# Row normalisation moved from GpSimd to VectorE and ScalarE in a four-layer kernel, with the first weight splits, transposes and half sums reordered

**Profiler page.** One profiled execution on the slowest core, in us unless ns is written; L12 is line 12 of the kernel. 1 busy time (PEld: TensorE's weight loads), 2 busy tenths in 40 slices (PEclk: granted clock), 3 DMA queues, 4 the chain that ended last, 5 costly groups with the idle time before them and its releaser, 6 DMA issues.

```text
span 1572.4 us, 28739 instructions
## 1 busy us (share of the span) xinstructions
PE 1491.6 (95%) x11536; PEld 1278.4 (81%) x11536; DVE 953.7 (61%) x1973; ACT 589.8 (38%) x1424; POOL 596.5 (38%) x482
## 2 busy tenths in 40 slices
PE   5899999999999987999799999999999999999986
PEld 4688888888888866887588988888899888888963
DVE  5666566666666666666745555565555546555587
ACT  2222132222213214442345444443544444443556
POOL 5644363544435415552253222231313222231248
PEclk8999999999999998999899999999999999999998
DMA  6011010101102003220111011010101101020201
GB/s 192 27 41 41 28 59 23 55 28 41 41 28 68 3 18 88 66 75 20 41 28 41 28 28 42 28 41 1 45 24 34 35 28 42 7 62 2 81 1 54
DMA packets 84301, 64.44 MB, mean 41 GB/s; under 512 B 7280, under 2 KB 71024, under 8 KB 84176
## 3 DMA queue, kind: packets, MB, share of 16 engines
q1 hardware_dynamic: 83600, 62.47, 13.6%
q10 hardware_dynamic: 576, 0.20, 0.1%
HBM read 60.56 MB, written 2.10 MB: 40 GB/s over the span
## 4 chain that ended last, share of the span: by engine, by line
PE 45%; DVE 2%; POOL 1%; ACT 1%; issue 1%; POOLq 0%
PE att_proj L70 33%; PE att_att L781 4%; PE att_sco L739 4%; PE att_att L756 2%; PE att_proj L703 1%; POOL att_probs_t L217 1%; PE att_sco L718 1%; PE att_proj L444 1%; PE att_sco L426 0%; DVE ffn_y L453 0%; DVE ffn_top L411 0%; ACT ffn_y L418 0%; ACT ffn_y L382 0%; ACT att_probs L1198 0%; DVE stats L366 0%
## 5 line engine op out<-in xcount | busy, mean ns | idle before, releaser
L144 POOL TENSOR_TENSOR att_w_lo<-w_raw,att_w_hi 128x512 fp32r<-128x512 f32 x158 | 199.7, 1290 | 168.1 <-ACT att_w_hi L139 168.1
L1355 POOL TENSOR_TENSOR att_probs<-att_probs,att_total 128x512 f32<-128x512 f32 x64 | 82.8, 1294 | 467.9 <-DVE att_total L1005 347.4
L70 PE MATMUL att_proj<-att_w_hi,kv_hi 128*128 128x256 f32 x768 | 222.9, 290 | 10.3 <-DVE kv_lo L243 10.2
L70 PE MATMUL att_proj<-att_w_hi,kv_lo 128*128 128x256 f32 x768 | 217.8, 284 | 0.0
L70 PE MATMUL att_proj<-att_w_lo,kv_hi 128*128 128x256 f32 x768 | 217.5, 283 | 0.0
L70 PE MATMUL att_proj<-att_w_hi,att_o_hi 128*128 128x512 f32 x512 | 206.5, 403 | 6.0 <-issue 3.9
L70 PE MATMUL att_proj<-kv_hi,att_w_hi 128*128 128x512 f32 x512 | 208.9, 408 | 1.5 <-DVE kv_lo L234 1.5
L70 PE MATMUL att_proj<-kv_lo,att_w_hi 128*128 128x512 f32 x512 | 203.0, 396 | 0.0
L70 PE MATMUL att_proj<-kv_hi,att_w_lo 128*128 128x512 f32 x512 | 202.9, 396 | 0.0
L70 PE MATMUL att_proj<-att_w_lo,att_o_hi 128*128 128x512 f32 x512 | 201.6, 394 | 0.0
L70 PE MATMUL att_proj<-att_w_hi,att_o_lo 128*128 128x512 f32 x512 | 201.5, 394 | 0.0
(11 more groups left out here) (167 smaller groups left out, 2893.1 us busy)
## 6 DMA issues: line engine op xcount, KB each, us to landing
w_raw<-in_wq SPq DMA_DIRECT2D x64, 256.0 KB, 2.9
w_raw<-in_wo SPq DMA_DIRECT2D x64, 256.0 KB, 2.8
w_raw<-in_wk SPq DMA_DIRECT2D x16, 256.0 KB, 2.8
w_raw<-in_wv SPq DMA_DIRECT2D x16, 256.0 KB, 3.2
w_raw<-in_gate_t SPq DMA_DIRECT2D x10, 256.0 KB, 2.8
w_raw<-in_up_t SPq DMA_DIRECT2D x10, 256.0 KB, 3.1
w_raw<-in_down_t SPq DMA_DIRECT2D x10, 256.0 KB, 3.0
spare<-in_ctx_t SPq DMA_DIRECT2D x4, 512.0 KB, 5.5
```

What stands on the lines that cost most here:

```text
L70: ins = eng.matmul(out, a, b, start=(first and n == 0), stop=(last and n == 3 * len(terms) - 1))
L144: eng.tensor_tensor(self.lo[:, chunk], self.raw[:, n % RAW_SLOTS], raw(self.hi[:, chunk]), ALU.subtract)\
L1355: eng.tensor_tensor(probs[:, u % 2, 0:n], probs[:, u % 2, 0:n], total[:, u % 2, 0:n].unsqueeze(2).broadcast_to([P, n, KL]), ALU.mult)\
```

**Old kernel.**

| what | value |
|---|---|
| median of 3 runs | 1577.52 us |
| profiled execution, its own time | 1574.44 us |
| span of its trace | 1572.4 us |
| TensorE matmul (PE) busy | 1491.6 us, 95% |
| VectorE (DVE) busy | 953.7 us, 61% |
| ScalarE (ACT) busy | 589.8 us, 38% |
| GpSimd (POOL) busy | 596.5 us, 38% |
| granted TensorE clock, mean | 0.978 |

**Computes.**

```python
x = x + xattn0(layernorm(x), ctx, ctx, mask, wq, wk, wv, wo)   # 32 query heads, 8 key heads of 128, rotary
x = x + int_ffn(layernorm(x), w_gate, w_up, w_down)            # 512 -> 1376 -> 512, silu(gate) * up, truncated to int8
x = x + xattn1(layernorm(x), ctx, Wq, Wk, Wv, Wo, q_w, k_w)    # keys of ctx and x together, rms norm of q and k
x = x + quant_ffn(x)                                           # layernorm, int8 linear, gelu, int8 linear

def layernorm(x, eps=1e-5):
    return (x - mean(x)) / sqrt(var(x) + eps)
```

**Modification.** It moves `normalise` of twenty tiles off GpSimd: tiles 0 to 3 of the first three layers and tiles 4 to 7 of the second attention layer go to VectorE, tiles 4 to 7 of the first attention layer to ScalarE as one activation with bias `-mean * rstd`, which `scale_rows` now finds as well. GpSimd takes the first weight splits instead (two of the feed-forward layer, two of the second attention layer), and holds further splits back until `rows_scaled` tells that the row scales are found. Some `lower_ctx`, weight loads, the statistics of tiles 4 to 7 and the product `qk_norm` change place in their queues. On TensorE, transposes and the half sums of output projections (`project`) move in front of, or between, instructions that wait. In the last layer, `find_scale` runs three tiles ahead of `dequant` where it ran two ahead.

```diff
 scale_rows:
-    rsqrt(chain, eng, st.var[:, some], st.rstd[:, some], st.tmp[:, some]).then_inc(st.rows_scaled, 1)
+    chain.step(rsqrt(chain, eng, st.var[:, some], st.rstd[:, some], st.tmp[:, some]))
+    eng.scalar_tensor_tensor(st.shift[:, some], st.agg[:, some, 0], -1.0, st.rstd[:, some], ALU.mult, ALU.mult)\
+       .then_inc(st.rows_scaled, 1)
 class Intake:
+    def normalise_late(self, eng, t):
+        st, ring = self.st, len(self.xn)
+        eng.wait_ge(st.rows_scaled, HALF * self.stage + t // 4 + 1)
+        need(eng, self.turned, t - ring + 1)
+        eng.activation(self.xn[t % ring], st.x[:, t], ACT.Identity, bias=st.shift[:, t:t + 1], scale=st.rstd[:, t:t + 1])\
+           .then_inc(self.xn_done[t // 4], 1)
 attention, tensor (second layer):
-                for j in range(KVH):
+                for j in range(3):
                     kv_job(0, 0, j)
                 intake.turn(eng, 4)
                 intake.turn(eng, 5)
+                kv_job(0, 0, 3)
                 q_job(0, 0)
+                intake.turn(eng, 6)
+                intake.turn(eng, 7)
                 q_job(0, 1)
                 turn_keys(0, 0)
-                intake.turn(eng, 6)
-                intake.turn(eng, 7)
 attention, tensor (end of the first layer):
-                for p in range(2):
-                    project(g, 0, 3, p)
+                project(g, 0, 3, 0)
                 weigh(u)
-                for t in range(4):
-                    project(g, 1, t, 0)
+                project(g, 0, 3, 1)
+                project(g, 1, 0, 0)
+                project(g, 1, 1, 0)
                 turn(u + 1)
+                project(g, 1, 2, 0)
                 weigh(u + 1)
+                project(g, 1, 3, 0)
 attention, vector (first layer):
-                for t in range(4):
-                    intake.lower_ctx(eng, t)
+                intake.lower_ctx(eng, 0)
+                intake.lower_ctx(eng, 1)
                 for t in range(4):
                     first_stats(t)
                 scale_rows(eng, st, chain, 0, 0)
-                first_stats(4)
-                first_stats(5)
-                for t in range(4):
+                intake.normalise(eng, 0)
+                intake.normalise(eng, 1)
+                intake.normalise(eng, 2)
+                intake.lower_x(eng, 0)
+                intake.normalise(eng, 3)
+                for t in range(1, 4):
                     intake.lower_x(eng, t)
+                for t in range(4, NT):
+                    first_stats(t)
                 eng.wait_ge(tables_landed, 64)
                 for j in range(KVH):
                     take(("kv", 0, 0, j))
-                first_stats(6)
-                first_stats(7)
                 scale_rows(eng, st, chain, 0, 1)
                 take_q(0, 0)
                 take_q(0, 1)
                 take_q(1, 0)
...
 attention, vector (second layer):
-                weights.split_chunk(eng, 0)
-                weights.split_chunk(eng, 1)
-                for t in range(2):
-                    intake.lower_x(eng, t)
-                    intake.lower_ctx(eng, t)
+                intake.normalise(eng, 0)
+                intake.normalise(eng, 1)
+                intake.normalise(eng, 2)
+                intake.lower_x(eng, 0)
+                intake.lower_ctx(eng, 0)
+                intake.normalise(eng, 3)
+                intake.lower_x(eng, 1)
+                intake.lower_ctx(eng, 1)
...
                 scale_rows(eng, st, chain, 2, 1)
+                take(("kv", 0, 0, 0))
+                intake.normalise(eng, 4)
+                intake.normalise(eng, 5)
+                take(("kv", 0, 0, 1))
+                take(("kv", 0, 0, 2))
+                intake.normalise(eng, 6)
                 intake.lower_x(eng, 4)
+                intake.normalise(eng, 7)
...
 last layer, vector:
-            for n in range(4, len(tail.ITEMS) + 2):
+            tail.find_scale(eng, chain, 4)
+            for n in range(5, len(tail.ITEMS) + 3):
                 if n < len(tail.ITEMS):
                     tail.find_scale(eng, chain, n)
-                tail.dequant(eng, n - 2)
+                tail.dequant(eng, n - 3)
 attention, scalar (first layer):
-                round_w(0, C_Q, C_Q + 1)
+                round_w(0, *range(C_Q, C_Q + GROUP))
...
                 copy_keys(0, 0)
+                intake.normalise_late(eng, 4)
+                intake.normalise_late(eng, 5)
                 intake.round_x(eng, 4)
+                intake.normalise_late(eng, 6)
                 intake.round_x(eng, 5)
+                intake.normalise_late(eng, 7)
...
 attention, gpsimd (first layer):
                 split_w(0, C_K, C_V)
-                split_w(0, C_Q, C_Q + 1)
-                for t in range(4):
-                    intake.normalise(eng, t)
+                intake.lower_ctx(eng, 2)
+                intake.lower_ctx(eng, 3)
+                eng.wait_ge(st.rows_scaled, 1)
+                split_w(0, *range(C_Q, C_Q + GROUP))
...
-                intake.normalise(eng, 4)
-                intake.normalise(eng, 5)
...
-                intake.normalise(eng, 6)
-                intake.normalise(eng, 7)
 attention, gpsimd (second layer):
-                for t in range(4):
-                    intake.normalise(eng, t)
+                split_w(0, C_K, C_V)
                 intake.lower_ctx(eng, 2)
                 intake.lower_ctx(eng, 3)
-                eng.wait_ge(w_split, 2)
+                eng.wait_ge(st.rows_scaled, 6)
                 split_w(0, C_Q, C_Q + 1)
                 split_w(0, C_Q + 2, C_Q + 3)
-                intake.normalise(eng, 4)
-                intake.normalise(eng, 5)
                 scale_keys(0, 0)
-                intake.normalise(eng, 6)
-                intake.normalise(eng, 7)
 int_ffn, gpsimd:
-            for t in range(4):
-                intake.normalise(eng, t)
-            split.need(eng, 0, 2)
+            weights.split_chunk(eng, 0, 0, 0, 0, P)
+            weights.split_chunk(eng, 1, 0, 0, 0, P)
+            eng.wait_ge(st.rows_scaled, 4)
             weights.split_chunk(eng, 2, 0, 0, 0, P)
 int_ffn, vector:
-            weights.split_chunk(eng, 0, 0, 0, 0, P)
-            weights.split_chunk(eng, 1, 0, 0, 0, P)
+            for t in range(4):
+                intake.normalise(eng, t)
             for t in range(4):
                 intake.lower_x(eng, t)
 int_ffn, tensor (first chunk):
-                        for t in range(4, 8 * h):
-                            intake.turn(eng, t)
                         eng.wait_ge(intake.x_split, 4 * h + 4)
                     pair_drained.need(eng, c, h + 1 - PAIRS)
                     for i in range(2):
+                        if isinstance(c, int) and c == 0 and h == 0 and i == 1:
+                            for t in range(4, NT):
+                                intake.turn(eng, t)
```

More of the change, by code:

```diff
@@ L638, in _ @@
                     eng.dma_start(st.x[:, t], x_rows[:, t]).then_inc(x_landed[t], 16)
-                weights.load(eng, 2)
-                weights.load(eng, 3)
+                for n in range(2, 6):
+                    weights.load(eng, n)
                 for t in range(4, NT):
                     eng.dma_start(st.x[:, t], x_rows[:, t]).then_inc(x_landed[t], 16)
-                weights.load(eng, 4)
-                weights.load(eng, 5)
             load_ctx(eng, st, late_stage, 1)
@@ L1059, in _ @@
                 take_q(1, 0)
[L1060 to L1067, removed]
+                for t in range(4, NT):
+                    intake.lower_x(eng, t)
                 eng.wait_ge(mask_landed, 32)
             else:
-                weights.split_chunk(eng, 0)
-                weights.split_chunk(eng, 1)
-                for t in range(2):
-                    intake.lower_x(eng, t)
-                    intake.lower_ctx(eng, t)
+                intake.normalise(eng, 0)
[6 more added lines that the diff above has]
+                intake.lower_ctx(eng, 1)
                 intake.lower_x(eng, 2)
@@ L1077, in _ @@
                 scale_rows(eng, st, chain, 2, 1)
-                for j in range(KVH):
-                    take(("kv", 0, 0, j))
+                take(("kv", 0, 0, 0))
[4 more added lines that the diff above has]
+                intake.normalise(eng, 6)
                 intake.lower_x(eng, 4)
+                intake.normalise(eng, 7)
                 intake.lower_x(eng, 5)
+                take(("kv", 0, 0, 3))
                 take_q(0, 0)
-                take_q(0, 1)
                 intake.lower_x(eng, 6)
                 intake.lower_x(eng, 7)
+                take_q(0, 1)
                 take_q(1, 0)
                 q_means(0)
+                q_refine(0)
                 take_q(1, 1)
-                q_refine(0)
             for u in range(UNITS - 2):
@@ L1092, in _ @@
                 scale_scores(u)
+                if rope and u == 0:
+                    take_q(1, 1)
                 take(work[0])
@@ L1108, in _ @@
             if not tail:
```

(41 more changed lines are left out.)

**Forecast.** With TensorE 95% busy, only its idle time and the clock lost around it could be won. Terms 22 - 4 + 2 + 2 = 22 us, 20 kept, gave 1557.5 us, in a range of 1547 to 1569 us.

**Outcome.** The edit saved 1.8% of the run time.

The changed kernel takes 1549.01 us (median of 4 runs, 1546.81 to 1549.63) beside 1576.1 us for the kernel before: 27.1 us less, ratio 0.9823 with a 95% interval of 0.9801 to 0.9844. Run again later it took 1549.4 us, ratio 0.9833 (0.9812 to 0.9853). Both lie in the stated range, near its lower end.

The account below looks back on a forecast made before the run.

Parts of the forecast that it names:

- First four tiles of each layer: Three intakes: four tiles ahead of each layer's first products, 1.53 us less per tile on VectorE, 6.1 us each, 18 in all.
- Second four tiles of the attention layers: Both attention layers' intakes: these tiles also leave GpSimd; TensorE has other work there, so only 4 us more gained.
- 4 us taken off for new waits on VectorE: Stretch from 30 us: VectorE, busy 8.88 of 10 us, gets more to do, so new waits cost 4 us.
- 2 us taken off for later waits: Of the summed 22 us only 20 are kept, since some will be lost in later waits.
- 2 us back from the clock: Shorter waits also shorten TensorE's stretches at a granted clock near 0.57: 2 us back.
- 2 us for the last layer's lookahead and the half sums: Deeper lookahead on the last layer's 13.6 us wait, ScalarE limiting its steady part: 1 us; moved half sums: 1 us.
- The way to a slower time: VectorE, ahead of normalisation and rotary products, holds TensorE longer; sixteen new tiles add 8.7 us: 1586 us; slower, chance 0.04.

**Why the prediction was right in direction and range, and too small in size.**

Main cause: the three intakes no longer wait for GpSimd's normalisation. TensorE's transposes of normalised tiles waited 29.4 us before the change and 14.4 us after it. With the intake of the second attention layer alone put back the kernel took 1560.6 us instead of 1549.4, with that of the first 1557.4 us, with that of the feed-forward layer 1553.4 us: 11.1 + 8.0 + 4.0 = 23.1 us of the 26.2 us that the whole change gave beside them. Finding the scales one tile further ahead in the last layer and the moved half sums, put back together, cost 3.1 us, the rest. An intake was put back whole, so the share of the normalisation itself and that of the moved weight splits are not parted, but for one set of four tiles (below). 20 us had been forecast, and 27.1 us were measured in the first comparison.

In idle time the forecast was near, by luck: its terms without the clock come to 18 us (18 + 4 for the tiles, 2 for the last layer and the half sums, less 4 and 2 for new and later waits), and TensorE's idle time fell by 17.6 us in one trace of the changed kernel and by 19.1 us in the other, but single terms were off both ways. The size was missed in the clock: 2 us were forecast, and the same products took 9.8 and 4.8 us less busy time.

- **First four tiles of each layer, forecast 6.1 us each from 2.07 us a tile on GpSimd against 0.54 us on VectorE: too large.** TensorE's waits for these twelve tiles fell from 22.9 to 13.1 us in the first trace, some 10 us instead of 18. In the first attention layer these tiles do not even stand ahead of the first products, as the forecast had it: products of the context start at 10.2 us of the span, the transposes at 20.2 us. The feed-forward intake gave 4.0 us in all, and in the second attention layer the first product starts 4.1 us earlier. VectorE's tile does not stay at 0.54 us: the median was 1.15 us in the attention layers and up to 1.49 us in the feed-forward layer, beside GpSimd's splits; with GpSimd held until two tiles were normalised, the median in the attention layers was 0.55 us.
- **Second four tiles of the attention layers, forecast 4 us because TensorE has other work there: too small.** TensorE's waits for them, 4.0 and 2.5 us before, are gone after the change (in the first layer these tiles went to ScalarE). With these four tiles alone on GpSimd again in the second attention layer, behind four weight splits, the kernel took 1556.2 us, 6.7 us more: 5.0 us of waits and 1.7 us of products at the low clock behind them. A wait of 2.4 us at that layer's first probabilities, which the sum did not have, is gone too.
- **4 us taken off for new waits on VectorE: too much.** VectorE did rise to 9.50 of 10 us in the stretch in question, but apart from the layers' starts TensorE's waits for single tiles are 0.3 to 1.0 us.
- **2 us taken off for later waits: right.** The first layer's lead of 9.7 us at its first probabilities falls to 6.8 us by the fourth, behind GpSimd's queue, where TensorE's two waits for the first probabilities grew from 3.1 to 6.1 us. With the first two units' probabilities normalised ahead of other work in that queue the kernel took 1543.4 us, 6.0 us less.
- **2 us back from the clock: right in direction, the mis-sized term.** In the second attention layer's intake alone TensorE is busy 5.4 us less with the same 558 products, at a granted clock of 0.95 instead of 0.87. With that intake put back the clock is 0.87 and 0.91 in two traces, and TensorE is busy 58 to 61 us in the stage instead of 55 to 56. How much of it comes back varies: two traces of the changed kernel differ by 5.0 us in busy time. Extra transposes that held the clock at 1.00 in the feed-forward intake gained 1.1 us in all, which is not resolved: there the clock was no lever by itself.
- **2 us for the last layer's lookahead and the half sums: right** (3.1 us, in runs that spread over 5.7 us). The 13.6 us wait of the last layer is still 12.4 us.
- **The way to a slower time, VectorE holding TensorE longer than GpSimd did,** did not come: VectorE's tile, even at 1.6 us, is below GpSimd's 2.07 us, and GpSimd was held still while the row scales were found. Without that hold the kernel took 1552.1 us, 2.7 us more, a size that its ratio to the kernel before does not confirm.

**What to carry to other kernels.**

Where GpSimd prepares the first operands of a stage, sum the whole stage up to the first steady unit, with every later wait for GpSimd's queue, and not only the first tiles: in the second attention layer the waits for the later tiles and the first probabilities (2.4 + 2.4 us) were worth as much as the earlier start of the first product (4.1 us). Price the clock over the stage as well, from the busy time of the same products at either level: here it gave 5 to 10 us of 27. It can pay to keep GpSimd still while VectorE runs a chain of small steps that another engine waits for (2.8 instead of 6.9 us for the chain here). After such a gain, look at the queue that now ends last: reordering GpSimd's queue in two units gave 6.0 us more.

**What the runs showed of the hardware.**

- VectorE's steps on 128x4 take 0.16 us alone and 1.2 us beside GpSimd's 1.25 us splits, one step for one split. The same holds for `normalise` of 128x512: 0.54 us alone, up to 1.6 us beside them, while a VectorE instruction with one operand in PSUM (`lower_x`) stays at 0.68 us. The Trainium skill, page "SBUF — State Buffer", section "Who interferes with whom", states that a VectorE instruction with two SBUF inputs, or in a two-port mode, and a GpSimd instruction that reads SBUF block each other for a whole instruction; the trace agrees, with these durations. That `normalise` runs in a two-port mode is not shown by a run.
- In the first microseconds of the span the windows tell a granted clock of 1.00, but the products take 0.41 us for 256 columns, as long as later at a granted 0.50 (774.7 to 777.1 us of the run with the second attention layer's intake put back). A window of the kernel before, and two products in it (start, us):

```profile
10.00:15.00 5.00, 4.82 (x27) 4.85 (x28) 4.81 (x13) 1.88 (x4) 1.49 (x2) 1.00 1.09 382
...
13.52 0.41 PE L70 MATMUL att_proj<-att_w_hi,kv_hi 128*128 128x256 f32 x1
...
14.04 0.28 PE L70 MATMUL att_proj<-att_w_hi,kv_hi 128*128 128x256 f32 x1
```

  Up to 13.7 us a product of 256 columns takes 0.41 us, after it 0.28 us. With 56 transposes ahead of them, the first 48 products took 6.0 us instead of 8.0, and TensorE then waited 1.3 us for VectorE.
- The low clock need not fall into the idle time itself: with extra work up to 2.2 us ahead of the first transpose of the second attention layer it fell on the products behind it (0.73 instead of 1.00).
- The same wait can be followed by either clock. Between two traces of the changed kernel one feed-forward stage of 152.5 us was 1.5 us longer. In both, TensorE waits 1.83 us ahead of the layer's second projection (`ffn_down`); in the longer one the granted clock is 0.57 in the 4 us behind the wait, in the shorter one 1.00. What decides it is open.
